# The last chunk's adapter in two halves, four banks for small products, and a written order of the last steps

### What does this kernel compute?

```python
h = x * (scale[:, None, :] * rsqrt(mean(x * x) + 1e-6))
val, gate = split(h @ up_w.T)              # 256 -> 2 * 1024
h = val * gelu(gate)
y = act_quant(h) @ weight_quant(down_w).T + x    # 1024 -> 256; scale by max |h| of a token
...
down = relu(einsum('bld,bnd->bln', y, Wd_b) + bd)    # 256 -> 128, weights per sequence
out = y + einsum('bln,bdn->bld', down, Wu_b) + bu    # 128 -> 256
```

### Which lines change?

The last chunk's adapter steps exist twice, for tokens 0 to 255 and 256 to 511 of the chunk, each with its own split, product, ReLU, add and store. Behind the last step that reads the gated layer's sum, small products rotate over banks 4, 5, 6 and 7, least recently used first. The steps behind the last up-projection slot are written out by hand. In L the products that need only the rounded part come before the wait for the remaining part.

```diff
+LAST_PARTS = 2
...
-    return out
+    return out[:out.index(("U", NCH - 1, tiles - 1, 1)) + 1] + last_steps()
+
+
+def last_steps():
+
+    p, c = NCH - 2, NCH - 1
+    return [("Z", c, 0), ("D", c, 1), ("Q", c, 3), ("X2", p, 0), ("L", p, 0), ("L1", p, 0),
+            ("L2", p, 0), ("T", c, 2), ("Q1", c, 3), ("Z", c, 1), ("D", c, 2), ("T", c, 3),
+            ("Y", p, 0), ("Y1", p, 0), ("X1", c, 0), ("X2", c, 0), ("D", c, 3), ("Z", c, 2),
+            ("Z", c, 3), ("X1", c, 1), ("X2", c, 1), ("L", c, 0), ("L1", c, 0), ("L2", c, 0),
+            ("L", c, 1), ("L1", c, 1), ("L2", c, 1), ("Y", c, 0), ("Y1", c, 0), ("Y", c, 1),
+            ("Y1", c, 1)]
...
+        def part_no(st):
+            return st[1] + st[2]
+
+        def part_cols(st):
+
+            if st[1] < NCH - 1:
+                return slice(0, CH)
+            size = CH // LAST_PARTS
+            return slice(st[2] * size, (st[2] + 1) * size)
...
+        out_read = steps.index(("E1", NCH - 1))
+        misc_banks, misc_freed, used = [], [], {6: -2, 7: -1}
+        for n, (st, _, free) in enumerate(misc):
+            if 4 not in used and steps.index(st) > out_read:
+                used[4], used[5] = -2, -1
+            bank = min(used, key=used.get)
+            last = used[bank]
+            misc_banks.append(bank)
+            misc_freed.append(misc[last][2] if last >= 0 else
+                              (y_out, 2 * NCH) if bank < 6 else None)
+            used[bank] = n
+
         def misc_bank(st, f=0):
-            return 6 + misc_at[st, f] % 2
+            return misc_banks[misc_at[st, f]]
...
                 def take_misc(st, f=0):

                     n = misc_at[st, f]
-                    if n >= 2:
-                        pe.wait_ge(*misc[n - 2][2])
+                    if misc_freed[n]:
+                        pe.wait_ge(*misc_freed[n])
                     return ps[:, misc_bank(st, f), :]
...
                     elif kind == "L":
                         dst = take_misc(st)
-                        pe.wait_ge(o4_hi_done, o4_n["X1", c] + 1)
-                        pe.wait_ge(o4_lo_done, o4_n["X1", c] + 1)
-                        three(pe, dst, [(wd_hi[:, b, k], wd_lo[:, b, k], o4_hi[:, k], o4_lo[:, k])
-                                        for k in range(KD)]).then_inc(l1_ready, 1)
+                        to = part_cols(st)
+                        pe.wait_ge(o4_hi_done, o4_n[("X1", c, st[2])] + 1)
+                        for k in range(KD):
+                            nc.tensor.matmul(dst[:, to], wd_hi[:, b, k], o4_hi[:, k, to],
+                                             start=k == 0, stop=False)
+                            nc.tensor.matmul(dst[:, to], wd_lo[:, b, k], o4_hi[:, k, to],
+                                             start=False, stop=False)
+                        pe.wait_ge(o4_lo_done, o4_n[("X1", c, st[2])] + 1)
+                        for k in range(KD):
+                            last = nc.tensor.matmul(dst[:, to], wd_hi[:, b, k], o4_lo[:, k, to],
+                                                    start=False, stop=k == KD - 1)
+                        last.then_inc(l1_ready, 1)
```

More of the change, by code:

```diff
@@ L114, in schedule, with chain @@
     behind = [[] for _ in range(len(slots) + NJ)]
-    def chain(c, begin, kinds, places):
+    def chain(c, begin, kinds, places, part=()):
         for group, at in zip(kinds, places):
-            behind[min(begin + at, len(behind) - 1)] += [(kind, c) for kind in group.split()]
+            behind[min(begin + at, len(behind) - 1)] += [(kind, c, *part)
+                                                         for kind in group.split()]
     for c in range(NCH):
@@ L138, in schedule @@
     for c in range(NCH):
-        chain(c, first["U", c] + 2 * tiles + 4, ADAPTER, ADAPTER_AT[c])
+        chain(c, first["U", c] + 2 * tiles + 4, ADAPTER, ADAPTER_AT[c], (0,))
     out = [(kind, 0) for kind in " ".join(NORM).split()] + [(NORM[0], 1)]
@@ L529, in build, with part_at @@
         pair_steps = list(pair_n)
+        def part_no(st):
[5 more added lines that the diff above has]
+            return slice(st[2] * size, (st[2] + 1) * size)
+        def part_at(st):
+            to = part_cols(st)
+            return slice(st[1] * CH + to.start, st[1] * CH + to.stop)
         misc = []
@@ L541, in build @@
                     "T": (qt_done, tn + 1), "D": (y_done, tn + 1), "Z": (x4_done, tn + 1),
-                    "L": (dnf_done, c + 1), "Y": (osb_done, 2 * c + f + 1),
-                }.get(kind)
+                    }.get(kind)
+                if kind == "L":
+                    free = dnf_done, part_no(st) + 1
+                if kind == "Y":
+                    free = osb_done, 2 * part_no(st) + f + 1
                 if free:
@@ L556, in o4_read @@
         def o4_read(n):
-            kind, c = list(o4_n)[n]
-            return (w_ready, 2 * c + 2) if kind == "N2" else (l1_ready, c + 1)
+            kind, c = list(o4_n)[n][:2]
+            return (w_ready, 2 * c + 2) if kind == "N2" else (l1_ready, part_no(list(o4_n)[n]) + 1)
         def sq_read(n):
@@ L818, in _ @@
                     if st[0] == "Y1":
-                        c = st[1]
+                        n, to = part_no(st), part_cols(st)
                         for f in range(KD):
-                            sp.wait_ge(osb_done, 2 * c + f + 1)
-                            sp.dma_start(y_v[:, f, cs(c)], osb[:, f]).then_inc(
+                            sp.wait_ge(osb_done, 2 * n + f + 1)
+                            sp.dma_start(y_v[:, f, part_at(st)], osb[:, f, to]).then_inc(
                                 out_stored[f], 16)
                 for f in range(KD):
-                    sp.wait_ge(out_stored[f], 16 * NCH)
+                    sp.wait_ge(out_stored[f], 16 * (NCH - 1 + LAST_PARTS))
             @block.gpsimd
@@ L1013, in take @@
                     elif kind == "X2" and c < NCH - 1:
-                        pool.wait_ge(o4_hi_done, o4_n["X1", c] + 1)
+                        pool.wait_ge(o4_hi_done, o4_n[("X1", c, st[2])] + 1)
                         nc.gpsimd.tensor_tensor(o4_lo[:], xc, o4_hi[:].bitcast(F32),
@@ L1123, in take @@
                         n = o4_n[st]
-                        if n:
+                        if n and not (kind == "X1" and st[2]):
                             act.wait_ge(*o4_read(n - 1))
@@ L1129, in take @@
                         else:
-                            act.wait_ge(x4_done, 4 * c + 4)
-                            nc.scalar.copy(o4_hi[:], x_t[:, :, cs(c)]).then_inc(o4_hi_done, 1)
+                            to = part_cols(st)
+                            act.wait_ge(x4_done, 4 * c + to.stop // P)
+                            nc.scalar.copy(o4_hi[:, :, to],
+                                           x_t[:, :, part_at(st)]).then_inc(o4_hi_done, 1)
                     elif kind == "W2":
@@ L1219, in take @@
                     elif kind == "L1":
-                        act.wait_ge(l1_ready, c + 1)
+                        to = part_cols(st)
+                        act.wait_ge(l1_ready, part_no(st) + 1)
                         if c:
                             act.wait_ge(l2_ready, 2 * c)
-                        nc.scalar.activation(dn_hi[:], ps[:, misc_bank(("L", c)), :], ACT.Relu,
+                        nc.scalar.activation(dn_hi[:, to],
+                                             ps[:, misc_bank(("L", c, st[2])), to], ACT.Relu,
                                              bias=vecs[:, V_BD, 0:1]).then_inc(dn_hi_done, 1)
@@ L1413, in take @@
                     elif kind == "X2" and c == NCH - 1:
-                        dve.wait_ge(o4_hi_done, o4_n["X1", c] + 1)
-                        nc.vector.tensor_tensor(o4_lo[:], xc, o4_hi[:].bitcast(F32),
+                        to = part_cols(st)
+                        dve.wait_ge(o4_hi_done, o4_n[("X1", c, st[2])] + 1)
+                        nc.vector.tensor_tensor(o4_lo[:, :, to], x_t[:, :, part_at(st)],
+                                                o4_hi[:, :, to].bitcast(F32),
                                                 ALU.subtract).then_inc(o4_lo_done, 1)
@@ L1529, in take @@
                     elif kind == "L2":
-                        dve.wait_ge(dn_hi_done, c + 1)
-                        nc.vector.tensor_scalar(dnf[:], ps[:, misc_bank(("L", c)), :],
+                        n, to = part_no(st), part_cols(st)
+                        dve.wait_ge(dn_hi_done, n + 1)
+                        nc.vector.tensor_scalar(dnf[:, to], ps[:, misc_bank(("L", c, st[2])), to],
                                                 vecs[:, V_BD, 0:1], 0.0, ALU.add,
                                                 ALU.max).then_inc(dnf_done, 1)
-                        dve.wait_ge(dnf_done, c + 1)
-                        nc.vector.tensor_tensor(dn_lo[:], dnf[:], dn_hi[:].bitcast(F32),
+                        dve.wait_ge(dnf_done, n + 1)
```

(24 more changed lines are left out.)

### What does the profiler show before the change?

How to read it: one execution, slowest core, us unless ns; L and a number is a source line. 1 busy time by engine, 2 the same in 40 slices (tenths; PEclk the granted TensorE clock), 3 DMA queues, 4 the chain that set the end, 5 groups by cost and what they waited for, 6 DMA issues and landing times.

```text
span 792.1 us, 11062 instructions
## 1 busy us (share of the span) xinstructions
PE 729.1 (92%) x3918; PEld 422.2 (53%) x3918; DVE 562.0 (71%) x653; ACT 502.3 (63%) x850; POOL 146.7 (19%) x135
## 2 busy tenths in 40 slices
PE   7797999999999999999999798999997898898984
PEld 5655334434344444444434276777775675676762
DVE  4486688888988888889981337466578667879673
ACT  4553678778777877777776735355555655456551
POOL 4266102020111100000057148202020011001010
PEclk9999899999999999999999899999998999899996
DMA  5799592634628362420133013100000000000001
GB/s 166 173 288 257 191 294 85 119 98 142 138 82 214 99 143 56 135 49 12 29 108 75 28 47 106 46 10 0 1 1 0 1 0 5 23 1 0 27 1 53
DMA packets 43013, 65.40 MB, mean 83 GB/s; under 512 B 22632, under 2 KB 24936, under 8 KB 39336
## 3 DMA queue, kind: packets, MB, share of 16 engines
q1 hardware_dynamic: 42960, 64.71, 29.9%
HBM read 44.83 MB, written 19.53 MB: 81 GB/s over the span
## 4 chain that ended last, share of the span: by engine, by line
PE 72%; DVE 11%; ACT 6%; issue 4%; DMA 3%; POOL 2%; SPq 2%; ACTq 0%; DVEq 0%; POOLq 0%
PE ps L1724 18%; PE ps L1740 15%; PE ps L350 9%; PE ps L352 8%; PE ps L351 8%; PE ps L1679 7%; DVE neg_max L1355 2%; PE ps L1702 2%; DVE std L1432 2%; PE ps L1823 1%; DMA q_st<-max_parts 1%; PE ps L1882 1%; DVE amax L1502 1%; DVE ht L1516 1%; SPq L580 1%
## 5 line engine op out<-in xcount | busy, mean ns | idle before, releaser
L1355 DVE TENSOR_REDUCE neg_max<-ps 128x1 f32<-128x1024 f32 x256 | 301.0, 1219 | 63.8 <-PE ps L1679 63.5
L1087 ACT ACTIVATE probs<-ps 128x512 f32<-128x512 f32 x512 | 264.8, 605 | 72.0 <-PE ps L1724 72.0
L1724 PE MATMUL ps<-q_st,k_st 50*128 50x512 f32 x384 | 146.5, 457 | 7.4 <-ACT probs L1087 5.8
L1740 PE MATMUL ps<-probs,v_aug 128*17 128x512 f32 x1024 | 138.5, 613 | 0.7 <-ACT probs L1087 0.7
L1724 PEld LDWEIGHTS ps<-q_st,k_st 50*128 50x128 f32 x384 | 65.3, 187 | 119.7 <-ACT probs L1087 106.6
L1679 PE MATMUL ps<-k_st,q_st 48*128 48x512 f32 x384 | 117.7, 445 | 3.2 <-DMA k_st<-d_im 2.8
L1679 PEld LDWEIGHTS ps<-k_st,q_st 48*128 48x128 f32 x384 | 53.4, 188 | 16.9 <-DVE neg_max L1355 5.9
L350 PE MATMUL ps<-up_hi,n_hi 128*128 128x512 f32 x128 | 56.3, 440 | 4.2 <-DVE ht L1492 4.1
L350 PE MATMUL ps<-n_hi,ffn_hi 128*128 128x512 f32 x128 | 55.7, 435 | 0.8 <-issue 0.8
L1470 DVE TENSOR_TENSOR gf<-act_sb,ps 128x512 f32<-128x512 f32 x32 | 21.9, 684 | 47.0 <-ACT act_sb L1174 46.8
L1432 DVE RECIPROCAL std<-std 128x512 f32<-128x512 f32 x12 | 40.2, 3351 | 17.3 <-ACT std L1148 17.3
(11 more groups left out here) (193 smaller groups left out, 1166.8 us busy)
## 6 DMA issues: line engine op xcount, KB each, us to landing
hyp_w<-in_hyp SPq DMA_DIRECT2D x16, 1024.0 KB, 6.9
d_im<-qk_sb SPq DMA_DIRECT2D x24, 256.0 KB, 6.1
k_st<-d_im SPq DMA_DIRECT2D x12, 384.0 KB, 8.4
q_st<-d_im SPq DMA_DIRECT2D x10, 384.0 KB, 5.8
d_im<-qk_sb SPq DMA_DIRECT2D x24, 128.0 KB, 2.8
d_im<-qk_more SPq DMA_DIRECT2D x12, 256.0 KB, 3.7
unit_raw<-in_ffn SPq DMA_DIRECT2D x8, 384.0 KB, 4.3
x_t<-in_x SPq DMA_DIRECT2D x4, 512.0 KB, 5.6
```

Source lines behind the costliest of these rows:

```text
L1087: nc.scalar.activation(probs[:, score_slot(m)], ps[:, ST_BANK + m % 3, :], ACT.Exp, scale=SCALE).then_inc(exp_done, 1)
L1355: nc.vector.tensor_reduce(neg_max[:, u % 2, col:col + 1], ps[:, bank:bank + 2, :].rearrange("p h x -> p (h x)"), axis=AX.X, op=ALU.max, ne ...
L1724: nc.tensor.matmul(ps[:, ST_BANK + m % 3, :], k_st[slot][to, key:key + P], q_st[slot][to, at:at + CH], start=True, stop=True).then_inc(st_ ...
L1740: last = nc.tensor.matmul(ps[32 * j:32 * j + HD + 1, AV_BANK, :], v_aug[:, quad // NQ * KT + kt, quad % NQ * JH + j, :], probs[:, score_sl ...
```

### How long did it take before?

| | |
|---|---|
| median of three runs | 796.02 us (792.11 to 798.87) |
| the profiled execution, own time | 793.85 us |
| its span | 792.1 us |
| PE busy in the span | 729.1 us (92%) |
| DVE busy | 562.0 us (71%) |
| ACT busy | 502.3 us (63%) |
| chain that ended last | PE 72%, DVE 11%, ACT 6%, issue 4%, DMA 3% |
| PE busy in 720 to 764 us | 40.92 us |
| PE busy in 764 to 792.1 us | 14.77 us |

### What was predicted before the run?

The prediction took one dependent chain at the kernel's end, not TensorE's throughput, to set the time. 8.0 us there, including 2.2 from earlier transposes, plus 1.2 us in the up-projection stages made 9.2 us: 786.8 us, range 783.5 to 790.5.

### Did it help?

New time over old: 0.9883, so faster.

The changed kernel takes 785.67 us (median of 20 runs, 778.49 to 792.19) against 794.11 us (787.91 to 802.35) for the kernel before in as many runs: a ratio of 0.9883, 95% interval 0.9856 to 0.9911. By that ratio it is 9.3 us faster (794.11 x 0.0117), and the interval allows 7.1 to 11.4 us.

The account below looks back on a forecast made before the run.

Parts of the forecast that it names:

- 8.0 us were forecast: End of the kernel: the last add ends near 781.2 instead of 789.28 us, 8.0 us less.
- the last value transposes come 2.2 us earlier: Kernel's end: four banks and the written order put the last value transposes at 774.7 instead of 776.97, 2.2 us.
- the other 5.8 us come from the half adapter and its overlap: Last adapter: half rounding copy and subtraction save 1.0 us; other half's products, clamp and add overlap; 5.8 us together.
- 1.2 us from four banks in the up-projection stages: Up-projection stages before the end: four banks act on two apparent bank waits of 1.7 and 1.2 us; 1.2 us counted.
- three ways to end at 797 us: Kernel's end: halves cost nearly whole operations, clock falls around 771, first small product waits for banks 4 and 5; 797 us.

### Why was the prediction right, and where its reasons were not?

**The time.** Forecast were 786.8 us and a gain of 9.2 us; measured were 785.67 us and 9.3 us by the ratio, 8.4 us between the medians. The gain lies where the forecast put it, in the tail, the stretch from the start of the last up-projection matmul to the end of the span: 8.0 us were forecast, and 8.8 us are measured (28.1 to 19.3 us), or 7.9 us against a second profile of the kernel before, whose tail took 27.2 us. That the sums agree to 0.1 us is luck: the profiled pair differs by 8.1 us, with more than forecast in the tail and nothing ahead of it, where 1.2 us were counted.

**The main cause.** In the tail every engine waits for the next link of one chain, and the change makes it shorter in four ways: the last value transposes, which end the quantised product, start 10.7 instead of 13.0 us into the tail, by banks and order (2.2 us); starting the last product down on the rounded part alone takes 1.0 us off (from the last transposes to the ReLU 4.09 us, against 5.07 us in the kernel before with filled waits); halving the adapter takes 3.1 us off (whole again, the tail took 22.4 us); and TensorE's clock no longer falls ahead of the last adapter (2.5 us: the kernel before with idle matmuls in its last waits took 25.6 instead of 28.1 us). Together these are the 8.8 us. They add up because they are steps on one way from the kernel before to the changed one: first the clock held up, then banks, order and the earlier start, last the halves. In another order the shares can differ. Each size rests on one profile of each kernel; between the medians the halves are worth 4.0 us.

**Forecast: the last value transposes come 2.2 us earlier.** Right to a tenth: 2.24 us. The reason was right in part: it took the gain from two waits on shared PSUM banks, of 1.75 and 0.54 us. But the 0.54 us is the idle time of the weight load; the matmuls before it ended at 773.36 us, 0.10 us before the transposes began. And with the written order but only the two shared banks the last value transposes start 12.0 us into the tail, so 1.0 us of the 2.2 is the order's and 1.2 us the banks'. Putting back the two shared banks alone cost 1.5 us of tail. Putting back the order alone cost 5.1 us, but with the clock at its lower level for 13.7 us, so its worth at one clock isn't known.

**Forecast: the other 5.8 us come from the half adapter and its overlap.** The size was nearly right and the reason wrong. This is the step that failed: the halves bring 3.1 us, and the rest is the clock (1.6 to 2.5 us) and the split wait in the product down (1.0 us). The forecast saw that the last products ran at 0.50, and did not ask whether the shorter waits would keep the clock up; it had the halves' overlap explain everything between 2.2 and 8.0 us. Half operations are also far from free: the rounding copy takes 0.62 us against 1.04, the subtraction 0.69 against 1.22, the ReLU 0.47 against 0.69, the clamp 0.48 against 0.75, the output add 0.42 against 0.75. The Trainium skill, page "VectorE: DVE Perf Modes", section on the TRN2 errata, gives (N + 151) / 0.96 ns for an fp32 tensor_tensor; by that, an estimate, 0.69 us for 512 and 1.22 us for 1024 elements, and the trace's subtractions agree with both.

**Forecast: 1.2 us from four banks in the up-projection stages.** The two waits of TensorE for a shared bank, of 1.7 and 1.2 us, did vanish. In the measured pair of profiles nothing was left of it: from the gated layer's last product to the last up-projection matmul it was 103.1 us before and 103.5 us after. The changed kernel won 1.0 us between VectorE's maxima at 735.80 and 744.76 us (9.92 us before), and lost 1.4 us between those at 693.24 and 704.48 us (9.84 us before), with a granted clock of 0.66 from 690 to 700 us against 0.83 before. Over the whole stretch both had 0.95, so it counts where the clock is low and not only for how long. The kernel with the whole adapter lost the same (0.83 granted between 680 and 700 us, as in the changed kernel, and 103.5 us). In two other kernels with four banks, at 0.91 there as in the kernel before, the stretch took 102.0 us, against 103.1 to 103.3 us in four profiles with two banks. So the term was sized about rightly (1.1 to 1.3 us) and can be lost to the clock in a given execution.

**Feared: three ways to end at 797 us.** One came: the first small product behind the gated layer waited 1.5 us in TensorE's queue for ScalarE's eviction of banks 4 and 5, and the freed banks paid for it. Half operations cost 56 to 68% of whole ones and not nearly 100%. The clock didn't fall at 771 us in the changed kernel, though TensorE waited 1.46 us there; it did fall at 768.3 and 769.4 us in the two kernels that had four banks and the old order, so the danger was real.

### What carries over to other kernels?

In a tail where one chain runs round four engines, cut the last unit of work in two and order the first half's steps ahead of the last arrivals; count half operations at about 60% of whole ones, and let a product start on the operand that is ready. Before crediting overlap, look at TensorE's granted clock in that stretch: filling the waits with matmuls that nobody reads separates the clock's part from the chain's in one run. Cut the span at a shared event and compare what follows it: here the earlier part scatters by 4 us over eight profiles, half of what was to be measured. And look at where in a stretch the clock was low: the same mean of 0.95 went with 102.0 and with 103.5 us.

### What did the runs show of the hardware?

The length of one wait did not decide whether the clock fell. In two kernels with four banks and the old order it fell at about 768.3 us, 0.9 us into a wait of TensorE of 1.57 us, and at about 769.4 us, 0.3 us behind the end of one of 1.58 us. It did not fall in a wait of 1.75 us at nearly the same place of the tail in the kernel before (it ended 6.5 us in, the others 7.3 us), nor in one of 1.74 us with the whole adapter in the written order; with four banks alone it fell a second time in a wait of 1.74 us for the same copy. What the matmuls around the wait had done differs between these kernels, and no run here isolates it. The Trainium skill, page "TensorE: Matmul & The Clock Gate", Part 1, says that a hardware monitor sets TensorE's clock by how busy it has been of late, to the full or half rate; the levels 0.50 and 1.00 and the falls in waits and soon behind them agree. And the same code granted another clock from one execution to the next: for the kernel before it came back at about 785 us once, for most of the product up, and stayed low to the end the other time, 0.9 us of tail apart.
